# Two transformer layers on one core: norms turned tile by tile, low parts on VectorE, output sums per tile, and a new order

**Profile.** The page is one execution under the profiler, slowest core; times in us unless marked ns, Lnnn a source line. Parts: engine busy times, 40 slices in busy tenths (PEclk is TensorE's granted clock), DMA queues, the critical chain, the costliest instruction groups (busy, mean ns, idle before and its releaser), DMA issues.

```text
span 1181.3 us, 20026 instructions
## 1 busy us (share of the span) xinstructions
PE 1100.4 (93%) x6910; PEld 744.8 (63%) x6910; DVE 791.2 (67%) x1607; ACT 838.7 (71%) x1951; POOL 444.9 (38%) x367
## 2 busy tenths in 40 slices
PE   2999998998989999999999999999999999999955
PEld 1667675666756666566666657766676666767454
DVE  6665757888478865788657765676648765585354
ACT  2788866679658786587966878687768778678601
POOL 3654446975379663896107300030002100020021
PEclk8899999999999999999999989999999999999976
DMA  7024210010000000001011063000000000000000
GB/s 197 10 68 135 82 63 28 10 29 27 11 19 19 27 19 20 10 19 46 19 37 41 24 110 53 15 31 21 28 19 28 19 19 19 19 19 19 28 1 9
DMA packets 48580, 41.82 MB, mean 35 GB/s; under 512 B 21217, under 2 KB 34401, under 8 KB 48481
## 3 DMA queue, kind: packets, MB, share of 16 engines
q1 hardware_dynamic: 47904, 39.50, 12.1%
q10 hardware_dynamic: 576, 1.05, 0.3%
HBM read 33.98 MB, written 6.55 MB: 34 GB/s over the span
## 4 chain that ended last, share of the span: by engine, by line
PE 74%; DVE 11%; POOL 9%; ACT 4%; issue 2%; DMA 0%; DVEq 0%; ACTq 0%; POOLq 0%
PE o_bank L1022 18%; PE s_pair L988 14%; PE pj_bank L999 14%; PE pj_bank L867 5%; PE pj_bank L1034 5%; PE pj_bank L868 4%; PE pj_bank L869 4%; POOL rot_b L792 3%; PE pj_bank L1068 2%; DVE negmax L1466 2%; PE pj_bank L1084 2%; DVE h_f L1415 2%; ACT arena L1225 2%; POOL cqT L794 2%; POOL rot_a L794 1%
## 5 line engine op out<-in xcount | busy, mean ns | idle before, releaser
L1466 DVE TENSOR_REDUCE negmax<-s_pair 128x2 f32<-128x1024 f32 x256 | 302.8, 1216 | 124.2 <-PE s_pair L988 123.3
L1225 ACT ACTIVATE arena<-s_pair,negmax 128x512 f32<-128x512 f32 x512 | 348.1, 704 | 43.0 <-DVE negmax L1466 41.6
L1235 ACT COPY arena<-pj_bank 128x512 f32<-128x512 f32 x512 | 267.5, 599 | 92.0 <-PE pj_bank L999 91.7
L999 PEld LDWEIGHTS pj_bank<-ident,arena 128*128 128x128 f32 x2048 | 224.6, 140 | 63.5 <-ACT arena L1225 41.2
L999 PE MATMUL pj_bank<-ident,arena 128*128 128x128 f32 x2048 | 259.3, 276 | 4.1 <-DVE rot_b L1448 2.5
L1022 PE MATMUL o_bank<-arena,v_sb 128*64 128x512 f32 x1024 | 236.3, 604 | 0.0
L792 POOL TENSOR_TENSOR rot_b<-rot_b,rope_cs 128x512 f32<-128x512 f32 x96 | 124.3, 1294 | 138.3 <-DVE rot_b L1448 138.2
L822 POOL TENSOR_TENSOR c_probs<-c_probs,c_negmax 128x512 f32<-128x512 f32 x32 | 34.0, 1064 | 353.0 <-DVE c_negmax L1495 353.0
L1022 PEld LDWEIGHTS o_bank<-arena,v_sb 128*64 128x64 f32 x1024 | 68.7, 138 | 135.5 <-issue 134.9
L988 PE MATMUL s_pair<-k_hi,q_hi 64*128 64x512 f32 x512 | 120.4, 458 | 13.8 <-POOL k_lo L810 9.2
L1225 ACT ACTIVATION_READ_ACCUMULATOR arena<-s_pair,negmax 128x1 f32 x512 | 112.7, 220 | 0.0
(11 more groups left out here) (171 smaller groups left out, 1667.0 us busy)
## 6 DMA issues: line engine op xcount, KB each, us to landing
r_sb<-r_s SPq DMA_DIRECT2D x128, 128.0 KB, 2.9
stage<-w SPq DMA_DIRECT2D x11, 256.0 KB, 3.1
vw_s<-x_new SPq DMA_DIRECT2D x8, 256.0 KB, 2.4
vw<-vw_s SPq DMA_DIRECT2D x32, 64.0 KB, 2.4
arena<-w ACTq DMA_DIRECT2D x4, 256.0 KB, 4.5
x_sb<-x SPq DMA_DIRECT2D x4, 256.0 KB, 3.3
cqT<-w SPq DMA_DIRECT2D x2, 512.0 KB, 9.8
wo<-w SPq DMA_DIRECT2D x2, 512.0 KB, 9.0
```

Of the source, the lines that this page charges most:

```text
L999: ins = pe.transpose(pj("t", g, i)[:, t * P:(t + 1) * P], probs[:, g % 2, t, head, kt * P:(kt + 1) * P], ident[:, :])
L1225: act.activation(probs[:, g % 2, t, head, :], scores("sm", g, t)[:, head, :], ACT.Exp, bias=negmax[:, g % 2, t, head:head + 1], accum_out= ...
L1235: act.copy(probsT[:, i // 2, i % 2, :], pj("t", g, i)).then_inc(S["pt_made"], 1)
L1466: dve.tensor_reduce(negmax[:, g % 2, t, :], scores("sm", g, t)[:, :, :], AX_X, ALU.max, negate=True).then_inc(S["max_made"], 1)
```

**Starting point.**

- measured, median of 3: 1182.78 us
- profiled execution, its own time: 1183.1 us
- its span in the trace: 1181.3 us
- TensorE busy: 1100.4 us (93%)
- ScalarE busy: 838.7 us (71%)
- VectorE busy: 791.2 us (67%)
- GpSimd busy: 444.9 us (38%)
- TensorE busy in 0 to 32 us: 9.33 us
- TensorE busy in 32 to 100 us: 66.78 of 68 us
- TensorE busy in 200 to 500 us: 285.00 of 300 us
- TensorE busy in 700 to 1100 us: 398.24 of 400 us
- TensorE busy in 1100 to 1182 us: 52.53 of 82 us

**Task.**

```python
def layer(x, cond, context):            # both layers, cut
    h = norm(x) * scale1(cond) + shift1(cond)
    x = attention(h, h) + x             # 16 heads; rope on q and k in layer 0
    h = norm(x) * scale2(cond) + shift2(cond)
    x = attention(h, context) + x       # rope in layer 0; layer 0 norms the context
    h = norm(x) * scale3(cond) + shift3(cond)
    return ff(h) + x                    # layer 0: gelu(h W1) W2; layer 1: a * gelu(gate) W2
```

**Change tried.** The normalised tiles are signalled one by one, and TensorE turns each as it comes. The low part of the norms in layer 0 moves from GpSimd to VectorE, and so do the rotation of the very first keys and their low part. In the last unit each of the four output tiles has a bank of its own (in the scores' buffers), is signalled by itself and gets its residual added by itself. The load of the first condition weights moves from SyncE's queue to the head of ScalarE's. Nearly all planned times are new, and with them the order on each engine.

```diff
 PAIR_TIMES (layer 0), UNIT_TIMES (layer 0), ONCE_TIMES: a few of the new times
-        "sm": (-10.42, 0.947),
-        "max": (-3.442, -1.248, 3.006, 3.118),
+        "sm": (-11.525, -1.182),
+        "max": (-3.651, -2.989, 0.351, 0.383),
...
-        "norm0": (-32.401,),
-        "shift0": (-21.086,),
-        "low0": (-21.121,),
+        "norm0": (-33.975,),
+        "shift0": (-27.703,),
+        "low0": (-21.821,),
...
     ("wlo",): (
-        -157.933, -56.722, -19.054, -13.167, -10.24, 6.679, 25.275,
+        -23.161, -21.577, -16.127, -7.949, -4.733, 10.452, 16.439,
...
-    ("ctxn",): (-9.182,),
-    ("ctxt", 0): (-8.886,),
+    ("ctxn",): (-3.647,),
+    ("ctxt", 0): (-10.597,),
...
+        def out_tile(u, t):
+            if u == UNITS - 1:
+                return s_pair[t // 2][:, t % 2, 0:D]
+            return acc("out", u)[:, t * P:(t + 1) * P]
...
-            return ("lo_pool" if rope(g) else "lo_dve"), "lo_" + x, g
+            return ("lo_pool" if rope(g) and (x, g) != ("k", 0) else "lo_dve"), "lo_" + x, g
...
-            sp.dma_start(raw[:, FIRST * N:(FIRST + 1) * N], w128[0][:, columns_of(0, "ada")]).then_inc(ada_in[0], 16)
+            act.dma_start(raw[:, FIRST * N:(FIRST + 1) * N], w128[0][:, columns_of(0, "ada")]).then_inc(ada_in[0], 16)
             for c in range(4):
...
-                elif kind == "low" and i[0] < B:        # GpSimd
-                    norm_low(*i)
...
-                pe.wait_ge(S["xn_made"], at("xn_made", "normalise", u, n))
                 claim("turn", u, n)
                 for t in range(QT):
+                    pe.wait_ge(S["xn_made"], at("xn_made", "normalise", u, n) - (QT - 1) + t)
                     ins = pe.transpose(pj("turn", u, n)[:, t * P:(t + 1) * P], x[:, t, :], ident[:, :])
...
+                if t == 0 and u == UNITS - 1:
+                    pe.wait_ge(S["exp_made"], at("exp_made", "exp", UNITS * PAIRS - 1, 2 * QT - 1))
                 for p in range(PAIRS):
-                    ins = pe.matmul(acc("out", u)[:, t * P:(t + 1) * P], oT[:, p, t * P:(t + 1) * P], wo[:, p, :],
+                    ins = pe.matmul(out_tile(u, t), oT[:, p, t * P:(t + 1) * P], wo[:, p, :],
                                     start=(p == 0), stop=(p == PAIRS - 1))
-                if t == QT - 1:
+                if t == QT - 1 or u == UNITS - 1:
                     ins.then_inc(S["acc_full"], 1)
...
+                if tuple(step) == ("rot_k", 0):         # VectorE, behind its product and shuffle
+                    dve.wait_ge(S["rope_mul"], at("rope_mul", *step))
+                    dve.tensor_tensor(b2, b2, rope_cs[:, 1, :], ALU.mult).then_inc(first_k, 1)
+                    dve.wait_ge(first_k, 1)
+                    dve.tensor_tensor(a, a, b2, ALU.add).then_inc(first_k, 2)
...
+                if by_tile:                             # last unit, first norm
+                    for t in range(QT):
+                        dve.wait_ge(S["acc_full"], at("acc_full", kind, u, t))
+                        ins = dve.tensor_tensor(x_new[:, t, :], out_tile(u, t), x[:, t, :], ALU.add)
+                    ins.then_inc(S["res_made"], 1)
+                    return
...
-                elif kind == "low" and i[0] >= B:       # VectorE
+                elif kind == "low":
                     norm_low(*i)
```

More of the change, by code:

```diff
@@ L92 @@
     True: {
[L93 to L100, removed]
-        "sm": (-10.42, 0.947),
-        "max": (-3.442, -1.248, 3.006, 3.118),
[L103 to L111, removed]
+        "q": (-26.352,),
+        "rot_q": (-19.29,),
+        "hi_q": (-18.255,),
+        "lo_q": (-16.146,),
+        "k": (-23.233,),
+        "rot_k": (-17.388,),
+        "hi_k": (-15.768,),
+        "lo_k": (-16.119,),
+        "sm": (-11.525, -1.182),
+        "max": (-3.651, -2.989, 0.351, 0.383),
+        "exp": (-10.89, -9.648, -6.83, -6.51, -0.91, -0.061, 0.837, 0.861),
@@ L112 @@
+        "recip": (10,),
+        "r": (6.473,),
+        "rc": (4.68,),
+        "t": (3.467, 3.668, 4.162, 4.825, 6.499, 6.5, 6.77, 7.35),
+        "tc": (3.599, 3.675, 3.792, 3.89, 4.844, 5.201, 5.473, 5.508),
+        "av": (16.531,),
+        "o": (23.937,),
+        "rd": (13.226,),
     },
     False: {
[L114 to L130, removed]
+        "q": (-18.626,),
+        "hi_q": (-19.359,),
+        "lo_q": (-11.692,),
@@ new lines @@
+        "k": (-19.073,),
+        "hi_k": (-19.209,),
+        "lo_k": (-12.313,),
+        "sm": (-11.47, -1.454),
+        "max": (-3.239, -2.653, 3.128, 3.492),
+        "exp": (-9.108, -6.854, -5.377, -4.831, -1.276, -0.963, -0.957, -0.892),
+        "recip": (7.933,),
+        "r": (5.994,),
+        "rc": (5.176,),
+        "t": (0.303, 0.94, 5.243, 5.395, 6.111, 6.466, 7.32, 7.535),
+        "tc": (2.101, 2.43, 4.535, 5.098, 5.192, 5.193, 5.76, 5.865),
+        "av": (15.59,),
+        "o": (28.949,),
@@ L131 @@
+        "rd": (10.391,),
     },
@@ L134 @@
     True: {
-        "norm0": (-32.401,),
-        "root0": (-28.989, -28.435, -27.949, -26.837),
-        "normalise0": (-26.675,),
-        "turn0": (-27.61,),
-        "shift0": (-21.086,),
-        "high0": (-26.69,),
-        "low0": (-21.121,),
[L142 to L178, removed]
+        "norm0": (-33.975,),
+        "root0": (-32.634, -32.633, -29.207, -29.049),
+        "normalise0": (-28.523,),
+        "turn0": (-28.777,),
@@ new lines @@
+        "shift0": (-27.703,),
+        "high0": (-29.767,),
+        "low0": (-21.821,),
+        "v": (-3.111, 1.006, 2.997, 12.966, 24.729, 42.915, 58.738, 62.061),
+        "bias0": (78.96,),
+        "out": (138.11, 138.157, 138.221, 138.968),
+        "res0": (143.377,),
+        "norm1": (143.742,),
+        "root1": (147.457, 147.831, 147.832, 149.799),
+        "normalise1": (150.512,),
+        "bias1": (145.548,),
+        "turn1": (151.401,),
+        "shift1": (152.987,),
+        "high1": (149.487,),
@@ new lines @@
+        "low1": (159.824,),
+        "load": (148.507,),
+        "cq": (157.167, 157.822, 161.232, 166.402, 170.487, 173.688, 184.287, 190.889),
+        "rot_cq": (160.251, 165.087, 167.757, 168.421, 176.859, 178.935, 189.682, 197.949),
+        "cs": (163.661, 170.076, 183.554, 198.872),
+        "turn_c": (167.965, 175.388, 189.435, 204.457),
+        "cmax": (174.001, 182.856, 194.986, 207.72),
+        "csub": (176.087, 186.537, 191.782, 207.43),
+        "cexp": (173.948, 187.057, 200.815, 208.447),
@@ new lines @@
+        "csum": (183.035, 200.361, 208.198, 217.011),
+        "cnorm": (179.862, 202.252, 207.635, 217.771),
+        "turn_p": (187.088, 204.389, 217.283, 219.161),
+        "cout": (214.427, 215.152, 217.13, 217.706),
+        "res1": (222.311,),
+        "norm2": (223.582,),
+        "root2": (224.736, 228.343, 230.829, 234.133),
+        "normalise2": (234.403,),
+        "bias2": (231.032,),
+        "turn2": (231.548,),
+        "shift2": (235.683,),
+        "high2": (229.308,),
+        "low2": (236.446,),
@@ L179 @@
+        "gate": (232.331, 234.289, 236.4, 246.658),
+        "gelu": (234.389, 234.789, 236.123, 243.985),
+        "fout": (250.836, 251.106, 251.107, 252.165),
+        "res2": (259.521,),
     },
     False: {
[L181 to L223, removed]
+        "norm0": (-34.334,),
+        "root0": (-31.864, -31.77, -31.234, -29.022),
@@ new lines @@
+        "normalise0": (-28.11,),
+        "turn0": (-29.037,),
+        "shift0": (-26.72,),
+        "high0": (-29.614,),
+        "low0": (-22.772,),
+        "v": (-8.47, -7.936, -4.722, 9.567, 21.18, 41.822, 78.093, 81.924),
+        "bias0": (35.968,),
+        "out": (145.604, 146.788, 147.517, 148.694),
+        "res0": (152.268,),
+        "norm1": (152.554,),
+        "root1": (155.686, 156.361, 160.652, 160.972),
+        "normalise1": (161.35,),
+        "bias1": (231.923,),
+        "turn1": (158.381,),
@@ new lines @@
+        "shift1": (162.479,),
+        "high1": (157.352,),
+        "low1": (165.904,),
+        "cs": (162.534, 167.656, 182.064, 185.029),
+        "turn_c": (167.689, 174.877, 185.258, 186.276),
+        "cmax": (168.485, 177.821, 185.75, 188.353),
+        "csub": (148.356, 160.948, 196.712, 197.855),
+        "cexp": (166.295, 174.21, 184.69, 190.537),
+        "csum": (180.725, 182.163, 195.418, 195.608),
+        "cnorm": (176.486, 188.836, 217.785, 223.274),
+        "turn_p": (184.386, 185.266, 200.892, 201.92),
@@ new lines @@
+        "cout": (200.328, 201.095, 201.651, 201.789),
+        "res1": (204.127,),
+        "norm2": (204.285,),
+        "root2": (208.42, 209.277, 209.887, 209.898),
+        "normalise2": (216.783,),
+        "bias2": (253.415,),
+        "turn2": (213.664,),
+        "shift2": (222.878,),
+        "high2": (219.27,),
+        "low2": (225.532,),
+        "gate": (219.905, 220.226, 225.312, 226.31),
+        "gelu": (221.82, 222.346, 224.366, 226.111),
+        "up": (220.894, 221.081, 225.39, 229.071),
@@ L224 @@
+        "hid": (227.994, 228.294, 232.072, 234.961),
```

(110 more changed lines are left out.)

**Outcome.** Change in run time: -1.1%.

The changed kernel takes 1169.18 us (median; 1167.64 to 1169.53), beside 1181.72 us for the kernel before: a ratio of 0.9893, 95% interval 0.9879 to 0.9907, or 12.5 us less. The profiled execution took 1169.53 us with a span of 1167.7 us, 13.6 us less than the span before; the profiled execution of the kernel before, at 1183.1 us, was one of its longer ones, which is why this is more than 12.5.

What follows compares the result with a forecast made beforehand. The prediction took TensorE to bound the kernel nearly everywhere, so that only its waits could be won. Start 4, middle 4 and tail 2 made 10 us together: 1173 us, range 1164 to 1181.

Steps and rivals of the forecast that it cites:

- Middle: TensorE's waits at first-layer norms, for normalised tiles and GpSimd's low norm: 5 + 2 us, counted as 4 for VectorE's in-order queue.
- The 0.8 us: Saving per norm from overlapping three of four turns with normalising; about 5 us over the middle's six waits for tiles.
- The low part: First-layer low norms, where TensorE waits 7.5 us in four places: each 0.6 us shorter on VectorE, 2 us together.
- Start: Chain to the first scores, which begin at 28.20 us: scores about 7 us earlier, of which 4 us last.
- The statistics: At the start, the new order puts them ahead of two weights' low parts on VectorE: worth about 2.5 us.
- The low norm on VectorE: At the start, 1.26 us on GpSimd against 0.69 for such a subtraction on VectorE: saves 0.6 us.
- The keys' steps: At the start, the first keys' two rotation steps and low part leave GpSimd's queue: about 3.5 us of the chain.
- Turning by tile: At the start, TensorE turning normalised tiles one by one gives 0.8 us.
- The warning that the context's turn follows in order: At the start, TensorE's next step, at 31.06 us, has its normalisation behind the first row maximum: 4 of 7 us kept.
- Tail: Last norms and output: hiding three turns saves 0.8 us at each of two norms, residual by tile under half; counted 2.
- The strongest way to slower: Eleven later first-layer low norms wait behind VectorE's row maxima, some 2 us each, start gaining nothing: about 1192 us; slower 0.08.

**Why the sum came out near, and which of its steps failed.**

**Main cause.** The largest part of the gain comes from the new order of the first layer's second norm, which keeps VectorE's normalised tiles from running beside GpSimd's rotation steps. Beside them, in three of the layer's four units, four tiles took 3.16 us in place of 1.11, and TensorE stood still for 2.0 us in front of the turn. Moving one planned time of the kernel before, GpSimd's bias (which waits for the tiles) ahead of its rotation steps, brought the tiles to 1.10 us and the kernel from 1180.8 to 1174.95 us, with no other part of the change: 5.9 us, about half of the 12.5. Moving the bias and the tiles of the changed kernel back behind the rotation brought it from 1169.2 to 1181.6 us, level with the kernel before. Why the same collision costs more in the changed kernel than in the kernel before isn't shown.

**The order and the code need each other.** The new code in the old order took 1180.6 us, no gain; the new order with the old code took 1197.1 us, 16 us slower. In that run's trace the low norms, left on GpSimd, stood behind a rotation at the third norm and behind both low parts of a pair at the second, and TensorE waited 7.2 us for them between 147 and 290 us, against 2.0 in the changed kernel. By that trace, moving them to VectorE is what lets GpSimd's other work go first. From 32 to 1110 us these waits grew by 17.0 us over the kernel before (24.5 against 7.5), about the 16 us lost; that they alone account for it wasn't tried apart.

**Middle: forecast 4 us, measured 11.0.** This is the step that failed, in size and in reason. The forecast took the 8.7 us that TensorE waited for normalised tiles as the length of normalising plus turning, to be shortened by 0.8 us at each of six places by turning tile by tile. Most of the wait was the collision: three of the six were 2.0 us each, and behind each of them TensorE's granted clock fell to about 0.6 for some 4 us (behind the first it was 0.93 over 171 to 195 us, 1.00 after the change). Two more, 1.04 us each at the first norms of later units, were a collision too: four tiles took 3.05 us there beside two steps of GpSimd. The tiles' row could have been read: 3.16 us for the four beside GpSimd, against 1.11 for the same four in the tail. The 0.8 us was itself read in the tail, where four turns take 1.12 us; in the first layer they took 0.66. With TensorE again turning only when all four tiles were there, the first layer lost only 1.9 us of its 11.0.

The low part was forecast to bring 2 us, but TensorE's wait for low norms went from 7.5 to 8.4 us between 32 and 1110 us. All four waits are at third norms, before and after. In three of them 2.0 us took the place of 1.5: at one of them the time from the end of the turn to the product that waits fell from 3.0 to 2.7 us, but the new order left TensorE only 0.7 us of other work in it, in place of 1.5. The fourth fell from 2.9 to 2.3 us.

**Start: forecast 4 us, measured 2.1.** The mechanism was right but for the tiles, with two terms too large. The first scores came 4.9 us earlier, not 7. The statistics start 1.7 us earlier rather than 2.5, since they now wait for the load of x until 5.13 us. The low norm on VectorE brought the 0.6 us forecast. The keys' steps brought 2.6 us rather than 3.5, as their sum and low part on VectorE took 1.56 and 1.59 us beside GpSimd in place of 0.69 each. Turning by tile, forecast at 0.8, brought nothing: with whole turns put back it was the same 18.1 us from the first statistics to the first scores. The warning that the context's turn follows in order held: TensorE waited 3.56 us for it, its normalisation standing behind the first row maximum. The new code in the old order, where it doesn't stand behind the maximum, had its first scores at 25.72 us and its context's turn at 29.76 us, as late as the changed kernel (29.75), and kept the same 2.0 us.

**Tail: forecast 2 us, measured 1.1.** Up to the shift of the last norm the tail did gain 1.8 us (41.5 to 39.7 us from the last output sums), and 1.5 of it went when TensorE turned whole norms again. The rest of the gain went back to the clock: the feed-forward's first products, at the lower level of 1.2 GHz, took 0.63 us each for 3.6 us before and for 5.3 us after, and 0.39 behind that.

**The strongest way to slower** was each low norm of the first layer held up some 2 us by row maxima on VectorE, for 1192 us. The second norm's low part did stand behind two maxima (from 184.38 us; it ran at 186.65), but TensorE had other work meanwhile and took up its result at 189.82 us without a wait. TensorE's waits are for the third norms' low parts: half a microsecond longer than with GpSimd in three units, 0.6 us shorter in the fourth. The figure of 1192 doesn't come out of its own terms either: eleven times 2 us, on the forecast less the start's 4, make about 1199.

**The sum.** 10 us were forecast and 12.5 measured (13.6 between the two profiled executions), because start and tail were put 2.8 us too high and the middle 6.4 too low (11.0 in the first layer less 0.6 in the second). That these errors partly cancel is luck; the range held, and the reasons for it held only at start and tail. Within the first layer, with the bias alone moved, the three stretches that have the collision took 423.5 us, against 430.7 before and 422.2 after: 7.2 of their 8.6 us. This is by one profiled execution each, that of the kernel before a long one; by the medians moving the bias is worth 5.9 us. The fourth stretch had no collision; its 2.4 us go with a shorter wait for its last low norm (2.9 to 2.3 us) and with the 5.7 us at the lower clock behind it, which the changed kernel's trace doesn't show. What each part of the change brought there wasn't separated.

**What to carry to other kernels.**

Before pricing a wait as the length of the work behind it, compare that work's duration at this place with its duration where nothing runs beside it. Here a group that took three times as long was a collision; order mended it, and turning by tile in the old order did not. A step that waits for the victim, placed ahead of the offender in the offender's queue, kept the two apart at no cost that these runs show. Work moved from a slow engine to a fast one is to be priced at the duration that it has beside the slow one.

**What the runs showed of the hardware.**

- Small VectorE instructions were let through one at a time between GpSimd's. In the changed kernel with its tiles put back behind the rotation, the first was turned at 182.55 us, the second at 183.67, right after GpSimd's product (182.25 to 183.52), and the last two from 185.01, after its sum (183.61 to 184.87): 3.13 us for four tiles that take 1.11 alone. The Trainium skill, page "SBUF — State Buffer", section "Who interferes with whom", says that `tensor_scalar` can take a pair of ports that VectorE shares with GpSimd, and that whoever comes first holds it for the whole instruction; the trace agrees, with these numbers.
- Subtractions and sums of two tensors in SBUF on VectorE lengthened as well, from 0.69 to as much as 1.78 us beside GpSimd (1.56 and 1.59 us at the first keys, 1.78 us at a second norm's low part), and GpSimd's own from 1.27 to as much as 1.73. The Trainium skill, page "SBUF — State Buffer", section "Who interferes with whom", also says that `tensor_tensor` with both inputs in SBUF contends with GpSimd's reads; the trace agrees, with these numbers.
- In the kernel before, each of the three waits of 2.0 us was followed by TensorE's lower level, 1.2 GHz: behind the first the products took 0.63 us, ahead of it 0.39 us, and the granted clock was 0.62 from 186.5 to 190 us, then 0.59 and 0.62 behind the other two (330 to 334 and 473.5 to 478 us). With the collision mended by the bias alone it was 1.00 from 171 to 195 us. Such a wait wasn't always followed by it: in the changed kernel two of the waits of 2.0 us for a low norm were (0.63 from 265.7 to 270 us, 0.57 from 406.2 to 410 us), but the third was not (1.00 from 547 to 551 us).
